# Moving scratch space and one search: a second normalisation that transposes in the attention's output bank, repeats looked for beside the shared layer, and slot tables in f16

## The chip, the cores and the metric

The kernel runs on one core of one Trainium2 chip. The metric is the device time of one execution in microseconds (us), median of three executions. A core has TensorE (PE in the profile, its weight loads PEld), VectorE (DVE), ScalarE (ACT), GpSimd (POOL) and SyncE (SP), each with its own instruction queue, in order; they wait for each other by counting semaphores. Matrix results land in PSUM, eight banks of 512 f32 columns in each of 128 partitions.

## The reference, cut to what matters

One transformer layer over 16 sequences of 128 tokens, 256 wide: cross attention with 32 heads of 8, then a mixture of 32 experts with a shared layer.

```python
x = x + attention(layernorm(x), ctx, rope positions) @ Wout + bout   # softmax over 128 keys, per batch
h = layernorm(x)
for each of 16 batches of 128 tokens:
    logits = h @ gate_w.T                     # 32 experts in 8 groups; top 3 groups, then top 6 experts
    w = 16 * topk(softmax(logits masked to the 3 groups), 6)
    slot = position of the token in its expert's queue, dropped from 48 on
    y = (silu(g) * u) @ w_down[e],  g, u = split(h[slot] @ w_gate_up[e])
    out = sum of w * y over the 6 experts + (silu(gs) * us) @ ws_down   # shared layer, 352 wide
x = x + out
```

## The kernel before, in words

**Attention** (function `attention`). Every engine runs the same loop over periods b = -3..16, each of eight steps g = 0..7. In period b it does the scores of batch b (`logits_k`, L716, and `logits_q`, L703, whose row maxima DVE takes at L590 and whose transposed maxima, L707, DVE copies at L597 and SP sends back into `qst` by a DMA), prepares batches b+1 to b+4, finishes the attention of o = b-1, and does the second normalisation of l = b-2. The order within a step is written out by hand for each engine.

PSUM in this stage: `SB` banks 0-1 and `STB` banks 2-3 hold scores, `OB` banks 4-5 the attention's output of a batch (`weigh_values`, L727, at g = 4 of period b and g = 0 of the next; transposed back at L735; divided by its sums in `normalise`, L603 and L606, which counts `attn_ok`), `M0` bank 6 and `M1` bank 7 are shared by many small products. Before the change the left half of `M0` takes in turn, within one period: the values' projection (L693), the transposed queries (L679, whole bank), the transposes of the second normalisation (`second.turn`, L236, at g = 4), and `project_out` (L749, at g = 6). The router's logits (`second.logits`, L252, at g = 6) go to the right half, where the attention's transposes (`transpose_attn`, L742) were before. ACT copies the transposed h as f16 (`second.high`, L241) and then the transposed attention (`attnT`, L511); DVE subtracts the f16 copy for a second f16 part (`second.low`, L245, at g = 5) and counts `hT_ok`. `project_out` waits for `attnT_ok` and for `hT_ok`, since it writes over what `low` reads. At g = 7 DVE waits for `project_out` (`wo_mm`), keeps the logits (L257), adds the residual (L623), then copies the maxima (L597), which PE needs before its next `logits_q`.

**Mixture** (function `mixture`). DVE routes (L1112 to L1158). The shared layer runs in four blocks k of 512 tokens: PE `up` (L184), three chunks each; ACT `gate` (L1039, L1041); a product by POOL (`gated`, L984), for the last block by DVE (L1172); PE `down` (L1261); ACT copies rows (`shared_rows`, L1047); POOL adds them (L989). POOL's queue also holds twelve gathers (`gather`, L994) by indirect DMA between these products. The slots' tokens come from 12 products of a place matrix with `tw[:, :, 0]` (`slot_tokens`, L1268) into `tpair` (L1165); `spread` (L1167) and `token_rows` (L1276, four products, ACT's copies at L1069) give every partition a row of all slots' tokens, `tokrow`.

Then 16 pairs of experts: PE `pair_up` (L1336), `pair_turn` (L1344), `pair_down` (L1354) and `combine` (L1366), the last two one and three pairs behind; DVE products (L1226), `matches` (L1212), `weighted` (L1219, L1221); ACT's silu and copies (L1078, L1082); POOL adds each pair's rows to the output in HBM by an indirect DMA (L1026). `slot_weights` (L1324), after the first `pair_up`, multiplies the place matrix with `tw[:, :, 1]`. `repeats` (L1193, 16 comparisons that also count, halves of eight) runs in DVE's queue at pairs 0 and 1, between `matches` and the next pair's product, and `destinations` follows it.

## Time and profile before

| | us |
|---|---|
| median of 3 executions (lowest, highest) | 381.58 (378.54, 383.33) |
| the profiled execution, time | 381.17 |
| the profiled execution, span of its instructions | 379.3 |

The profile is one execution. Busy times are by engine; an idle stretch ahead of an instruction is given in brackets with the instruction that ended it. A matmul in f32 stands as two records in the trace. Matmuls are pipelined, so the ends given for them are later than the start of the next: the pace of PE is read from start to start.

### The profile page before, as it was taken

The page shows a single profiled execution, that of the slowest core. Times are in us where ns is not written, and L with a number is a line of the kernel's source. Part 1 is how long each engine was busy: PE and PEld are TensorE (multiplying, and loading weights), DVE is VectorE, ACT ScalarE, POOL GpSimd, SP SyncE. Part 2 cuts the span into 40 slices and gives each one's busy share as a digit, 9 for nine tenths or more (in the row PEclk, how much of TensorE's full clock was granted, in tenths as well). Part 3 has the DMA queues.
Part 4 walks back from the last instruction along what each step waited for, and adds up shares of the span by engine and source line. Part 5 has one row for each costly group of instructions (what it writes and reads, how often), then busy time and mean ns, then how long its engine had stood idle before and what let it go on. Part 6 is the DMA issues. An engine that isn't in the chain of part 4 may idle for free. (4 is left out here: it accounts for less than half of the span.)

```text
span 379.3 us, 9060 instructions
## 1 busy us (share of the span) xinstructions
PE 314.9 (83%) x3150; PEld 217.6 (57%) x3150; DVE 231.3 (61%) x661; ACT 199.4 (53%) x388; POOL 164.3 (43%) x288
## 2 busy tenths in 40 slices
PE   0758997999889799989978778489998789799990
PEld 0446775777666577767756555246664575355550
DVE  4496686767776776777766653594933036743550
ACT  3236767777767587768674672543223441233330
POOL 5555552366325434643350011634488630144445
PEclk9978999999999999999999999789999899899997
DMA  7511104444434344541222100403032454771112
GB/s 177 167 35 37 38 17 122 111 136 128 134 96 129 127 126 115 136 124 48 59 74 79 38 14 16 129 6 86 0 104 79 115 173 146 210 229 20 18 18 20
DMA packets 32781, 34.48 MB, mean 91 GB/s; under 512 B 8887, under 2 KB 27104, under 8 KB 32736
## 3 DMA queue, kind: packets, MB, share of 16 engines
q1 hardware_dynamic: 22861, 20.52, 19.1%
q10 hardware_dynamic: 7251, 10.82, 9.9%
q0 software_dynamic: 2624, 2.56, 3.8%
q8 instruction: 26, 0.43, 0.5%
q14 instruction: 19, 0.16, 0.2%
HBM read 24.26 MB, written 6.34 MB: 81 GB/s over the span
## 5 line engine op out<-in xcount | busy, mean ns | idle before, releaser
L473 ACT ACTIVATE pw<-bank 128x512 f32<-128x512 f32 x128 | 76.9, 601 | 54.1 <-PE bank L727 35.4
L590 DVE TENSOR_REDUCE mx<-bank 128x4 f16<-128x512 f32 x128 | 87.2, 684 | 16.7 <-PE bank L703 16.5
L343 POOL TENSOR_TENSOR turned<-turned 128x256 f32<-128x256 f32 x30 | 21.1, 725 | 83.9 <-DVE turned L583 83.9
L703 PE MATMUL bank<-kz,qst 128*128 128x512 f16 x128 | 48.8, 383 | 8.4 <-issue 5.0
L716 PE MATMUL bank<-qst,kz 128*128 128x128 f16 x512 | 49.8, 220 | 2.6 <-DMA qst<-mxs 2.6
L716 PEld LDWEIGHTS bank<-qst,kz 128*128 128x128 f16 x512 | 37.3, 98 | 11.4 <-ACT pw L473 2.6
L1026 POOL DMA_INDIRECT out<-ac,dst x16 | 23.6, 1474 | 43.0 <-ACT ac L1082 32.1
L184 PE MATMUL bank<-hT,WSG 128*128 128x512 f16 (+1 forms) x144 | 35.2, 399 | 2.9 <-ACT ac L1041 1.6
L727 PE MATMUL bank<-pw,V 128*32 128x128 f32 x1024 | 34.7, 276 | 0.0
L727 PEld LDWEIGHTS bank<-pw,V 128*32 128x32 f32 x1024 | 25.9, 109 | 9.1 <-issue 8.4
L184 PEld LDWEIGHTS bank<-hT,WSG 128*128 128x128 f16 (+1 forms) x144 | 15.9, 113 | 18.8 <-issue 4.4
L597 DVE COPY mxs<-bank 8x128 f16<-8x128 f16 x64 | 13.2, 206 | 20.9 <-PE bank L707 20.9
L1261 PE MATMUL bank<-WSD,ac 128*128 128x256 f32 (+1 forms) x96 | 23.0, 396 | 3.2 <-POOL ac L984 3.2
L749 PE MATMUL bank<-WO,attnT 128*128 128x256 f32 x64 | 17.5, 397 | 7.8 <-DVE hT L245 7.8
L1261 PEld LDWEIGHTS bank<-WSD,ac 128*128 128x128 f32 (+1 forms) x96 | 19.0, 200 | 7.1 <-POOL ac L984 4.2
L216 POOL TENSOR_SCALAR nb<-mv 128x1 f32<-128x1 f32 x16 | 3.6, 224 | 44.8 <-DVE mv L211 44.6
L354 POOL TENSOR_TENSOR tokst<-turned,tokst 128x256 f16<-128x256 f32 x30 | 20.1, 670 | 4.4
L516 ACT COPY kT<-bank 128x1024 f16<-128x1024 f16 x16 | 16.3, 1018 | 8.5 <-PE bank L686 8.4
L703 PEld LDWEIGHTS bank<-kz,qst 128*128 128x128 f16 x128 | 12.5, 98 | 11.8 <-issue 11.5
L1336 PE MATMUL bank<-ring_gu,xbT 128*64 128x352 f32 x104 | 18.6, 478 | 0.7 <-ACT xbT L913 0.7
L1039 ACT ACTIVATE sg<-bank 128x512 f32<-128x512 f32 (+1 forms) x12 | 7.2, 596 | 21.5 <-PE bank L184 18.6
L749 PEld LDWEIGHTS bank<-WO,attnT 128*128 128x128 f32 x64 | 10.9, 189 | 13.1 <-ACT attnT L511 11.4
(191 smaller groups left out, 648.3 us busy)
## 6 DMA issues: line engine op xcount, KB each, us to landing
ring_gu<-in_L_ffn_w_gate_up ACTq DMA_DIRECT2D x18, 352.0 KB
kz<-kT SPq DMA_DIRECT2D x64, 64.0 KB, 2.0
ring_dn<-in_L_ffn_w_down ACTq DMA_DIRECT2D x9, 352.0 KB
ring_gu<-in_L_ffn_w_gate_up SPq DMA_DIRECT2D x8, 352.0 KB
X<-in_x SPq DMA_DIRECT2D x4, 512.0 KB, 7.4
table<-h SPq DMA_DIRECT2D x16, 128.0 KB, 1.8
out<-X SPq DMA_DIRECT2D x4, 512.0 KB, 3.1
ring_dn<-in_L_ffn_w_down SPq DMA_DIRECT2D x4, 352.0 KB
```

Source lines behind the costliest of these rows:

```text
L184: ins = pe.matmul(to[0:n, :], self.WSG[:, c, u, w * SHARED + a:w * SHARED + a + n], hT[:, v, c, 512 * k:512 * k + 512], start=(j == 0), st ...
L343: eng.tensor_tensor(rot[:, part], t1[:, part], t2[:, part], ALU.add).then_inc(rot_ok[w], 1)
L354: eng.tensor_tensor(tokst[m.par][:, w, :, a:a + HD], r, hi, ALU.subtract)
L473: act.activation(pw[g % 4][:, :], STB[g % 2][:, :], ACT.Exp, scale=SCALE).then_inc(exp_ok, 1)
L590: dve.tensor_reduce(mx[u // 2 % 2][:, u % 2:8:2], SB[u % 2][:, :].rearrange("p (j t) -> p j t", j=4), axis=AX.X, op=ALU.max, negate=True). ...
L703: pe.matmul(SB[u % 2][:, :], qst[m.par][:, u, :], kz[m.par][:, :, u, :], start=True, stop=True).then_inc(s_mm, 1)
L716: ins = pe.matmul(STB[g % 2][:, j * P:j * P + P], kz[m.par][:, j, g, :], qst[m.par][:, g, :], start=True, stop=True)
L727: ins = pe.matmul(OB[m.par][32 * j:32 * j + 32, (g % 4) * P:(g % 4) * P + P], V[m.par][:, a:a + SLOT], pw[g % 4][:, j * P:j * P + P], star ...
L749: ins = pe.matmul(M0[:, 0:D], attnT[:, c, :], WO[:, c, :], start=(c == 0), stop=(c == DK - 1))
L1026: pool.indirect_dma_start(out[0:T, :], bass.IndirectOffsetOnAxis(ap=dst[0:USED, k:k + 1], axis=0), ys[j][0:USED, :], None, bounds_check=T ...
L1261: ins = pe.matmul(DN[m % 2][:, 0:D], ac[k % 2][0:n, f, j * P:j * P + P], WSD[0:n, f, :], start=(f == 0), stop=(f == 2))
L1336: ins = pe.matmul(EB[k % 2][lane, 0:2 * INNER], xbT[:, c, e * CAP:e * CAP + LANE], ring.gu[place][:, e % 2, c, :], start=(c == 0), stop=(c ...
```

## The change

Three parts. In the attention, the second normalisation's transposes and logits move from `M0` to the bank of the attention's output of batch o (free once `normalise(o)` has read it): `turn` waits for `attn_ok` and no longer for the queries' copy; `project_out` no longer waits for `hT_ok`, and `project_v` no longer for `lg_ok`; `weigh_values` waits for `lg_ok`; ACT copies `attnT` ahead of `high`; `low` moves from g = 5 to g = 6 and `logits` with `keep_logits` to the end of g = 7. In the mixture, `token_rows` moves on PE from behind the third block's `down` to behind `up(3, 1)`, its copies on ACT to behind `gate(3, 1)`, and `repeats` on DVE from the pairs to between the last block's products. The place matrix and the slot tables become f16: the tokens as they are, the weights as two f16 parts (one product, one copy, one subtraction on DVE, 24 products on PE instead of 12).

```diff
@@ -504,11 +504,10 @@
...
                         act.wait_ge(attnT_mm, o.n + 1)
-                    if g == 5 and inside(l):
-                        second.high(act, l.n, M0[:, 0:D])
-                    if g == 5 and inside(o):
                         at_least(act, wo_mm, o.n)
                         act.copy(attnT[:, :, :], M0[:, D:2 * D].rearrange("p (c t) -> p c t", c=DK)).then_inc(attnT_ok, 1)
+                    if g == 5 and inside(l):
+                        second.high(act, l.n, OB[o.par][:, 0:D])
                     if g == 6 and inside(m2):
@@ -617,8 +616,6 @@
...
                         dve.wait_ge(wo_mm, o.n + 1)
-                        if inside(l):
-                            second.keep_logits(dve, l.n, M0[:, D:D + NE])
                         dve.wait_ge(x_biased, o.n + 1)
@@ -634,9 +631,10 @@
...
                         dve.bn_stats(st2[:, o.n, :], X[:, o.n, :]).then_inc(st2_ok, 1)
-                    if g == 5 and inside(l):
-                        dve.wait_ge(attnT_ok, l.n + 2)
-                        second.low(dve, l.n, M0[:, 0:D])
+                    if g == 7 and inside(l):
+                        second.keep_logits(dve, l.n, OB[o.par][:, D:D + NE])
+                    if g == 6 and inside(l):
+                        second.low(dve, l.n, OB[o.par][:, 0:D])
                     if g == 3 and inside(o):
@@ -688,7 +686,6 @@
...
                 at_least(pe, x1_ok, m.n - 2)
-                at_least(pe, second.lg_ok, m.n - 3)
                 pe.wait_ge(second.gwT_ok, 1)
@@ -722,6 +719,7 @@
...
                     at_least(pe, attn_ok, m.n - 1)
+                    at_least(pe, second.lg_ok, m.n - 2)
                 for j in range(4):
@@ -744,7 +742,6 @@
...
                 pe.wait_ge(attnT_ok, m.n + 1)
-                at_least(pe, second.hT_ok, m.n)
                 for c in range(DK):
@@ -795,16 +792,16 @@
...
                     if g == 4 and inside(l):
-                        pe.wait_ge(qst_ok, min(m1.n + 1, NB))
-                        second.turn(pe, l.n, M0, identf)
+                        pe.wait_ge(attn_ok, o.n + 1)
+                        second.turn(pe, l.n, OB[o.par], identf)
                     if g == 4 and inside(o):
...
                         project_out(o)
-                    if g == 6 and inside(l):
-                        second.logits(pe, l.n, M0[:, D:D + NE])
+                    if g == 7 and inside(l):
+                        second.logits(pe, l.n, OB[o.par][:, D:D + NE])
             periods(pe, period)
@@ -824,6 +821,7 @@
...
         wt = sb("wt", [P, NB, NE])
+        flags = [wt[:, i * NB // 2:(i + 1) * NB // 2, :].rearrange("p b e -> p (b e)").bitcast(F16) for i in range(2)]
         smx = sb("smx", [P, NB])
@@ -836,8 +834,10 @@
...
         io64 = sb("io64", [P, 2 * LANE])
-        place = sb("place", [P, R, 2 * LANE])
-        tw = sb("tw", [P, R, 2, NE])
+        place = sb("place", [P, R, 2 * LANE], F16)
+        tn = sb("tn", [P, R, NE], F16)
+        wf = sb("wf", [P, R, NE])
+        tw = sb("tw", [P, R, 2, NE], F16)
         xg = sb("xg", [P, R, ROW])
@@ -1061,12 +1061,12 @@
...
             gate(3, 1)
+            for g in range(NPAIR // GANG):
+                act.wait_ge(row_mm, g + 1)
+                act.copy(tokrow[:, GANG * g:GANG * g + GANG, :], TB[g % 2][:, :].rearrange("p (k l) -> p k l", k=GANG)).then_inc(row_ok, 1)
             shared_rows(2, 0)
...
             shared_rows(2, 1)
-            for g in range(NPAIR // GANG):
-                act.wait_ge(row_mm, g + 1)
-                act.copy(tokrow[:, GANG * g:GANG * g + GANG, :], TB[g % 2][:, :].rearrange("p (k l) -> p k l", k=GANG)).then_inc(row_ok, 1)
             shared_rows(3)
@@ -1154,7 +1154,7 @@
...
             own_r = own[:, :].unsqueeze(1).broadcast_to([P, R, NE])
-            dve.tensor_tensor(tw[:, :, 0, :], own_r, tok[:, :].unsqueeze(2).broadcast_to([P, R, NE]), ALU.mult).then_inc(tt_ok, 1)
+            dve.tensor_tensor(tn[:, :, :], own_r, tok[:, :].unsqueeze(2).broadcast_to([P, R, NE]), ALU.mult).then_inc(tt_ok, 1)
             dve.tensor_tensor(place[:, :, :], io64[:, :].unsqueeze(1).broadcast_to([P, R, 2 * LANE]),
@@ -1166,32 +1166,41 @@
...
                               tpair[:, :].unsqueeze(2).broadcast_to([P, NPAIR, P]), ALU.mult).then_inc(spread_ok, 1)
-            for f in range(3):
+            def gated(f):
                 n = FC[f][1]
...
                 dve.tensor_tensor(ac[1][0:n, f, :], ac[1][0:n, f, :], sg[(9 + f) % 2][0:n, :], ALU.mult).then_inc(ac3_ok, 1)
+
+            def repeats(half):
+
+                dve.wait_ge(wt_in, 16)
+                for k in range(NPAIR // 2 * half, NPAIR // 2 * half + NPAIR // 2):
+                    dve.wait_ge(row_ok, k // GANG + 1)
+                    later = tokrow[:, k:k + GANG - k % GANG, :].rearrange("p k l -> p (k l)")[:, LANE:]
+                    n = (GANG - k % GANG) * P - LANE
+                    at_least(dve, flag, k - 1)
+                    dve.tensor_scalar(flags[k % 2][:, 0:n], later, tpair[:, k:k + 1], None, ALU.is_equal, ALU.add,
+                                      accum_out=again[:, k:k + 1]).then_inc(flag, 1)
+            gated(0)
+            gated(1)
+            repeats(0)
+            gated(2)
+            repeats(1)
             for r in range(1, R, 2):
...
                 dve.wait_ge(xg_in[r], 16)
-            dve.tensor_tensor(tw[:, :, 1, :], own_r, xg[:, :, D:ROW], ALU.mult).then_inc(tw_ok, 1)
+            dve.tensor_tensor(wf[:, :, :], own_r, xg[:, :, D:ROW], ALU.mult).then_inc(tw_ok, 1)
+            dve.wait_ge(tw_ok, 1)
+            dve.tensor_copy(tw[:, :, 0, :], wf[:, :, :]).then_inc(tw_ok, 1)
+            dve.wait_ge(tw_ok, 2)
+            dve.tensor_tensor(tw[:, :, 1, :], wf[:, :, :], tw[:, :, 0, :], ALU.subtract).then_inc(tw_ok, 1)
...
                     step(dve.tensor_copy(wpair[rows, :], ZB[1][rows, w:NE:2]))
-
-            def repeats(half):
-
-                dve.wait_ge(row_ok, NPAIR // GANG)
-                dve.wait_ge(ac3_ok, 3)
-                for k in range(NPAIR // 2 * half, NPAIR // 2 * half + NPAIR // 2):
-                    later = tokrow[:, k:k + GANG - k % GANG, :].rearrange("p k l -> p (k l)")[:, LANE:]
-                    n = (GANG - k % GANG) * P - LANE
-                    at_least(dve, flag, k - 1)
-                    dve.tensor_scalar(sg[k % 2][:, 0:n // 2].bitcast(F16), later, tpair[:, k:k + 1], None, ALU.is_equal, ALU.add,
-                                      accum_out=again[:, k:k + 1]).then_inc(flag, 1)
@@ -1228,8 +1237,6 @@
...
                 matches(k)
-                if k < 2:
-                    repeats(k)
                 if k == 1:
@@ -1265,7 +1272,7 @@
...
                 for r in range(R):
-                    ins = pe.matmul(TB[0][:, 0:NE], place[:, r, :], tw[:, r, 0, :], start=(r == 0), stop=(r == R - 1))
+                    ins = pe.matmul(TB[0][:, 0:NE], place[:, r, :], tn[:, r, :], start=(r == 0), stop=(r == R - 1))
                 ins.then_inc(tt_mm, 1)
@@ -1299,12 +1306,12 @@
...
             up(3, 1)
+            token_rows()
             for m in tiles(2, 0):
...
                 down(m)
-            token_rows()
             for m in tiles(3):
@@ -1318,10 +1325,11 @@
...
-                pe.wait_ge(tw_ok, 1)
+                pe.wait_ge(tw_ok, 3)
                 pe.wait_ge(dn_ok, NB)
-                for r in range(R):
-                    ins = pe.matmul(ZB[1][:, 0:NE], place[:, r, :], tw[:, r, 1, :], start=(r == 0), stop=(r == R - 1))
+                for half in range(2):
+                    for r in range(R):
+                        ins = pe.matmul(ZB[1][:, 0:NE], place[:, r, :], tw[:, r, half, :], start=(r + half == 0), stop=(r == R - 1 and half == 1))
                 ins.then_inc(tw_mm, 1)
...
                 pe.wait_ge(xb_ok[w], R // 2)
```

## Rows read from the trace of the kernel before

**Rows 1.** The page: busy time of each engine; DVE's group of row maxima.

```profile
PE 314.9 (83%) x3150; PEld 217.6 (57%) x3150; DVE 231.3 (61%) x661; ACT 199.4 (53%) x388; POOL 164.3 (43%) x288
...
L590 DVE TENSOR_REDUCE mx<-bank 128x4 f16<-128x512 f32 x128 | 87.2, 684 | 16.7 <-PE bank L703 16.5
```

**Rows 2.** Stretches: length, busy by engine, granted clock (1.00 is full), DMA share, GB/s.

```profile
65.30:216.90 151.60, 135.56 (x1811) 102.69 (x1811) 107.86 (x259) 108.64 (x199) 63.21 (x132) 1.00 0.37 104
...
298.00:312.00 14.00, 10.99 (x53) 8.28 (x50) 3.20 (x13) 7.33 (x22) 5.74 (x9) 0.88 0.53 164
312.00:327.00 15.00, 11.63 (x82) 6.72 (x84) 11.26 (x51) 2.46 (x8) 0.00 (x0) 1.00 0.58 180
327.00:363.00 36.00, 36.00 (x258) 19.64 (x257) 16.20 (x45) 11.41 (x34) 16.26 (x11) 0.95 0.39 91
```

**Rows 3.** Waits from 60 to 240 us: who waited for whom, total, times, longest.

```profile
PE bank L749 <- DVE hT L245: 7.8, 14, 1.6
...
PE bank L716 <- DMA qst<-mxs: 2.6, 4, 0.9
```

**Rows 4.** Timeline of one attention period: start, duration, instruction, idle before it.

```profile
138.58 0.42 DVE L606 TENSOR_TENSOR attn<-bank,rec 128x256 f32<-128x256 f32 x1
...
139.09 0.44 PE L236 MATMUL bank<-identf,h 128*128 128x128 f32 x2
...
140.75 0.39 ACT L511 COPY attnT<-bank 128x256 f32<-128x256 f32 x1
...
141.07 0.38 PE L703 MATMUL bank<-kz,qst 128*128 128x512 f16 x1
...
141.17 0.42 DVE L245 TENSOR_TENSOR hT<-bank,hT 128x256 f16<-128x256 f32 x1 [0.19 <-ACT attnT L511]
...
141.75 1.10 PE L749 MATMUL bank<-WO,attnT 128*128 128x256 f32 x4 [0.29 <-DVE hT L245]
...
142.47 0.42 PEld L252 LDWEIGHTS bank<-gwT,hT 128*128 128x128 f16 x6
142.69 0.30 PE L252 MATMUL bank<-gwT,hT 128*128 128x32 f16 x6
...
142.84 0.38 PE L716 MATMUL bank<-qst,kz 128*128 128x128 f16 x4
...
143.12 0.38 PE L703 MATMUL bank<-kz,qst 128*128 128x512 f16 x1
...
143.33 0.39 PE L716 MATMUL bank<-qst,kz 128*128 128x128 f16 x4
...
143.89 0.38 PE L703 MATMUL bank<-kz,qst 128*128 128x512 f16 x1 [0.17 <-DVE mxs L597]
```

**Rows 5.** Timeline around the shared layer's last two blocks.

```profile
283.21 5.34 PE L184 MATMUL bank<-hT,WSG 128*128 128x512 f16 x24
...
284.15 2.29 DVE L1167 TENSOR_TENSOR xbT<-identf,tpair 128x2048 f16<-128x2048 f32 x1
...
284.59 2.69 POOL L994 DMA_INDIRECT xg<-table,toki  x1 [0.30 <-issue]
...
288.65 1.27 POOL L984 TENSOR_TENSOR ac<-ac,sg 96x512 f32<-96x512 f32 x1
...
290.01 0.60 ACT L1039 ACTIVATE sg<-bank 128x512 f32<-128x512 f32 x1 [2.92 <-POOL ac L984]
...
300.51 1.10 PE L1276 MATMUL bank<-xbT,ones 128*128 128x512 f16 x2 [2.05 <-ACT cum L1069]
...
301.40 6.58 PE L1261 MATMUL bank<-WSD,ac 128*128 128x256 f32 x24
```

**Rows 6.** Timeline of the first pairs on PE.

```profile
313.42 2.87 PE L1324 MATMUL bank<-tw,place 128*128 128x32 f32 x24
...
325.38 0.42 PE L1344 MATMUL bank<-identf,ac 128*88 128x128 f32 x2 [2.04 <-DVE ac L1226]
```

**Rows 7.** DVE's groups from 240 to 330 us: count, busy, mean ns, idle before.

```profile
L1193 DVE TENSOR_SCALAR_CACHE_REDUCE sg<-cum,tpair 128x448 f16<-128x448 f16 (+3 forms) x16 | 6.5, 474 | 0.0
```

## The prediction

> **What bounds the kernel now.** First the page's busy shares [rows 1]: PE is busy 83% of the span, no other engine over 61%, so PE is the engine to look at; but the share is a mean over stages, and the question in each stage is what PE still waits for. So I read busy time and clock by stretches next [rows 2]. Attention (65 to 217 us): PE is busy 135.6 of 151.6 at full clock, with short gaps. End of the shared layer (298 to 312): busy 11.0 of 14, and the clock is 0.88 on the mean. First expert pairs (312 to 327): busy 11.6 of 15, DVE 11.3, POOL nothing. The remaining pairs (327 to 363): PE never idle, clock 0.95 on the mean. Then, in the stretches with gaps, the waits and the order of instructions: [rows 3, 4] for attention, [rows 5] for the shared layer, [rows 6, 7] for the pairs. All sums below are made against the profiled execution, 381.17 us (span 379.3); the median of the three runs is 0.4 above it.
>
> **Attention, step by step.** PE waits 14 times, 7.8 us, ahead of L749 for DVE's `low` [rows 3]. One period [rows 4] shows this wait and a second one behind it, ahead of L703 for DVE's copied maxima. L703 starts at 141.07; L749 can only start at 141.75 because `low` ends at 141.59; `attnT` was ready at 141.14 and now comes ahead of `high` on ACT. With `hT_ok` gone from `project_out`, L749 follows L703 at once. The second gap: after L749 come six logits products, then DVE keeps the logits, adds the residual and copies the maxima, and the second L716 is followed by its L703 only 0.56 later (143.33 to 143.89). With the logits behind the maxima, DVE's copy comes earlier and that wait goes too.
>
> The new order from L703 to the L703 after next, by start to start [rows 4]: L703 0.21 (143.12 to 143.33), L749 0.94 (141.75 to 142.69), L716 with a transposed maximum 0.28 (142.84 to 143.12), L703 0.21, then L252. Its six weight loads took 0.42; behind the long f32 L749 they were nearly hidden (0.15 to the next start), behind L703 I charge them whole, 0.42. Then L716, at most 0.28. Sum 2.34, against 2.82 now (141.07 to 143.89): 0.48, say **0.5 us** a period. The bounds: nothing at all, if another wait takes the place, and 0.75 (both gaps without the charge). `low` moves behind the maximum of the first L703, which DVE can't begin before 141.45 and which takes 0.68 [rows 1], so `low` ends near 142.6, ahead of L252 at 141.07 + 0.21 + 0.94 + 0.28 + 0.21 = 142.7; `high` starts one copy later, 0.39, which that covers. If this cover fails, L252 and the next batch's L716 wait as long.
>
> The added waits: `turn` waits for `attn_ok`, with the group's scores queued behind it on PE and the exponentials on ACT behind these. DVE's product ends at 139.00, and L236 starts at 139.09 already, with `transpose_attn`, which needs the same count, right behind [rows 4]: no cost. `lg_ok` ahead of `weigh_values` is of the previous period's end, four steps old: no cost; as many waits are taken away in `project_v` and `project_out`.
>
> Thirteen full periods (14 such waits less the one of the batch with no successor): 13 x 0.5 = 6.5. That last one waited 1.6 [rows 3]; `attnT` must still come after its exponential, so I count half of it, 0.75. In the last period the logits of batch 14 now stand behind a shared up-projection, at the stage's very end, where nothing covers them: +0.35 (0.42 at most). Attention: **-6.9 us** (0 to -10).
>
> **Shared layer.** `slot_tokens` was 24 f32 records; L1324, of the same form, took 2.87 [rows 6], and as 12 f16 products, at 0.07 a weight load (0.42 for six [rows 4]), it takes 0.84: 2.0 saved, but that doesn't reach the end, as the third block's `down` has to wait for POOL's product, done at 289.92 [rows 5]. What the earlier place of `token_rows` does is worse than it looks. PE reaches it about 2 us ahead of today, near 286.6 (283.21 + 5.34 - 2.0, [rows 5]), does two products, and the third waits for ACT's first row copy. On ACT that stands behind `gate(3, 1)`, which starts at 290.01 because POOL's product is late [rows 5]; two activations and a copy of as many columns, some 0.55 each from start to start (an estimate from the 0.60 of this row), put the first copy at 291.7, the second at 292.2. So PE stands from about 287 to 291.7, and two `down` pairs and `up(3, 2)`, which could begin at 289.9, begin at 292.3. They took until 298.46 less the two products then in front of the wait, about 7.9: they end at 300.2.
>
> On the other side, today PE waits 2.05 us for the row copies until 300.51, and L1261's last block starts at 301.40 and takes 6.58 [rows 5], since the clock stood at 1.2 GHz for part of it after that wait: 12% of 14 us, 1.7 us lost [rows 2]. A stand of 4.7 us will bring the clock down as a wait of 2.05 did, so I move this 1.7 ahead instead of striking it: the two `down` pairs end at 301.9, the last block takes 6.58 - 1.7 = 4.9 to 5.2, and PE is through at about 307.1, against 307.98: **-0.9 us**. Bounds: -2.6 (no fall of the clock) to +2 (a fall twice as long). The f16 weight split adds a copy and a subtraction to DVE, at most 0.56 each, while PE does the first `pair_up`: about nothing.
>
> A row on the moved `repeats`: POOL's gather of 284.59 took 2.69 and ended 0.84 after DVE's `spread`, which ran from 284.15 to 286.44 [rows 5]; some DVE work holds POOL's gathers. By the Trainium skill ("SBUF — State Buffer", "Who interferes with whom") this is an exclusive hold by a DVE instruction with two SBUF inputs or in a two-port mode, and the form of `tensor_scalar` that also writes its accumulator is not among them; the trace agrees for `spread`, and no row here has that form beside a gather. By that rule the sum stays as it is; by the opposite it would be the third rival below. I cost it at nothing because POOL's gathers then wait for nothing new, and with a price in the rival if not.
>
> **Pairs.** `repeats` is 16 comparisons, 6.5 us [rows 7], with nothing on PE to fill it: at 325.38 a `pair_turn` has waited 2.04 for DVE's product behind them [rows 6]. PE was idle 15 - 11.63 = 3.4 in this stretch [rows 2]; that goes. `slot_weights` falls from 2.87 to 24 x 0.07 = 1.7, or to 1.3 at L716's pace of four products in 0.22 to 0.28; I take 1.5: -1.4. DVE's own queue without `repeats` has 11.3 - 6.5 = 4.8 us of work in these 15, so it is not late next; PE is. And without that wait the clock's fall after it, 5% of 36 us, 1.8, has no cause. Sum 3.4 + 1.4 + 1.8 = 6.6, taken as **-6.5 us** (-3 to -8). The pairs after that are PE's own work, and the tail of scatters follows the last pair at the same distance.
>
> **Sum.** 381.17 - 6.9 - 0.9 - 6.5 = 366.9; I give **367 us**.
>
> **The rivals.** (1) Another wait takes the attention's place. PE already waits four times, up to 0.9, for the DMA that returns the maxima [rows 3], and a shorter period gives that DMA less room between DVE's copy and L716. For it: the period can't be shorter than this transfer allows. Against: four times in thirteen periods, and its start moves ahead with DVE's copy. Then attention gives 1 instead of 6.9: 372.8. (2) The pairs don't come earlier, as something else (weights, destinations) is late next: only `slot_weights` counts, 1.4 for 6.5: 372.0. Against: DVE's remaining 4.8 us. (3) The shared layer loses: `repeats` hold the gathers for half their 6.5 us, or the clock stays low through the section, and PE is through 4 us later: 381.17 - 6.9 + 4 - 6.5 = 371.8. (4) Slower than before: `turn` now stands behind `normalise` on PE, and if DVE, whose work between L590 and the next period now runs without pause, gets there late, all of PE's queue stands. Each us of lateness costs 13 us; it decides from 14.3/13 = 1.1 us a period; at 2 us the time is 366.9 + 26 = 393. Against: the 0.09 us between the two today, and DVE's idle time (107.9 busy of 151.6 [rows 2]).
>
> **How the numbers follow.** Forecast 0.58, (1) 0.2, (2) 0.08, (3) 0.1, (4) 0.04. The low end, 362, has attention at -9.5, the shared layer at -2.6 and the pairs at -7; the high end, 373.5, takes in rivals 1 to 3. A change of under 2% (7.6 us) can hardly be told from none here: 374 is that line. Faster by more: 0.87, the forecast, most of rivals 1 to 3; within 2%: 0.09, their combinations; slower: 0.04.
>
> **What would show it.** Attention: L749 right behind L703 with no wait for L245, L252 behind the second L703. Shared layer: PE idle at about 287 to 291.7 (less the attention's gain) in the middle of L1276, the clock down after it, no wait ahead of the last L1261. Pairs: L1324 at about 1.5, no gap at `pair_turn`, clock 1.00. I am wrong if L749's wait is replaced by one ahead of L236, L716 or L703, if the pairs still wait for DVE, or if gathers stretch beside L1193's successor.

## The result and the profile after

| | median, us (lowest to highest) | ratio to before, 95% interval | profiled execution, span |
|---|---|---|---|
| before, same chip | 381.49 (378.54 to 383.33) | 1 | 379.3 |
| changed | 359.91 (357.65 to 361.63) | 0.944 [0.936, 0.952] | 359.0 |

The change gives 21.6 us; 14.3 were forecast (367, range 362 to 373.5), so the time lies below the range. Run again in two of the groups of experiments below, the changed kernel took 364.32 and 361.48, which is 16.2 and 18.1 us less than the kernel before beside it (0.961 and 0.957, both above the interval of the table). So that interval does not hold the spread from group to group, and some of the 21.6 may be luck.

In the kernel after, the line numbers have moved: `project_out` is L746 (was L749), `logits_q` L700 (L703), `logits_k` L713 (L716), `slot_weights` L1332 (L1324), `pair_up` L1344, `pair_turn` L1352, `token_rows` L1283 (L1276), `repeats` L1182 (L1193), `down` L1268 (L1261), the last normalisation's aggregate still L211.

The page's first rows, of after, against [rows 1]: 20.3 us less span, of which PE's busy time holds 9.9 (314.9 to 305.0); what went is idle time, the work that f16 saves, and time at the low clock.

```profile
PE 305.0 (85%) x3138; PEld 213.3 (59%) x3138; DVE 231.3 (64%) x663; ACT 197.8 (55%) x388; POOL 163.8 (46%) x288
...
L589 DVE TENSOR_REDUCE mx<-bank 128x4 f16<-128x512 f32 x128 | 87.3, 686 | 21.6 <-PE bank L700 21.4
```

Stretches of after. The columns are those of [rows 2]; the first runs from the second `project_out` to the fourteenth, as the first of [rows 2] does.

```profile
65.92:205.57 139.65, 132.34 (x1812) 103.02 (x1811) 105.84 (x259) 107.35 (x200) 63.93 (x133) 1.00 0.41 114
...
279.30:283.00 3.70, 3.66 (x11) 2.77 (x12) 3.52 (x17) 1.84 (x4) 2.96 (x3) 0.61 0.46 122
...
299.00:314.00 15.00, 14.92 (x126) 7.71 (x124) 9.41 (x29) 4.47 (x14) 3.06 (x2) 1.00 0.81 229
314.00:341.00 27.00, 27.00 (x202) 14.68 (x201) 12.43 (x34) 8.86 (x26) 12.89 (x9) 1.00 0.42 93
```

The attention's stretch is 12 us shorter for the same work (151.60 to 139.65), the first pairs leave PE 0.08 us idle in 15 instead of 3.4, and the clock no longer falls in the pairs. The new low stretch (0.61) lies in the shared layer.

To split the 20.3 us exactly I take the last BATCH_NORM_AGGREGATE (L211), the end of the attention, in both traces: 238.70 before, 226.13 after. **Attention: -12.57. Mixture: -7.73** (140.60 to 132.87).

The waits of after in the attention (60 to 224 us), against [rows 3]: `project_out` no longer waits for `low`; the wait for the returned maxima is no longer than it was (2.3 against 2.6), and nothing new has come.

```profile
PE bank L700 <- issue: 4.3, 4, 1.6
...
PE bank L713 <- DMA qst<-mxs: 2.3, 5, 0.6
...
PE bank L746 <- ACT attnT L508: 0.7, 1, 0.7
```

One period of after, the steps of [rows 4].

```profile
167.91 0.42 DVE L605 TENSOR_TENSOR attn<-bank,rec 128x256 f32<-128x256 f32 x1
...
168.42 0.44 PE L236 MATMUL bank<-identf,h 128*128 128x128 f32 x2
...
170.40 0.38 PE L700 MATMUL bank<-kz,qst 128*128 128x512 f16 x1
...
170.62 1.03 PE L746 MATMUL bank<-WO,attnT 128*128 128x256 f32 x4
...
171.43 0.41 DVE L245 TENSOR_TENSOR hT<-bank,hT 128x256 f16<-128x256 f32 x1
171.48 0.39 PE L713 MATMUL bank<-qst,kz 128*128 128x128 f16 x4
...
171.76 0.38 PE L700 MATMUL bank<-kz,qst 128*128 128x512 f16 x1
...
171.96 0.23 PEld L252 LDWEIGHTS bank<-gwT,hT 128*128 128x128 f16 x6 [0.15 <-issue]
171.99 0.30 PE L252 MATMUL bank<-gwT,hT 128*128 128x32 f16 x6
...
172.14 0.38 PE L713 MATMUL bank<-qst,kz 128*128 128x128 f16 x4
...
172.44 0.38 PE L700 MATMUL bank<-kz,qst 128*128 128x512 f16 x1
```

From L700 to the one after next: 0.22 + 0.86 + 0.28 + 0.23 + 0.15 + 0.30 = 2.04, against 2.82 before and 2.34 forecast. The undisturbed period, from `project_out` to `project_out`, is 12.15 before and 11.37 after: 0.78 less, as 2.82 to 2.04 says. `turn` (L236) starts 0.09 after DVE's product ends: its new wait costs nothing.

The shared layer of after, against [rows 5].

```profile
269.38 3.59 DVE L1167 TENSOR_TENSOR xbT<-identf,tpair 128x2048 f16<-128x2048 f32 x1
269.54 1.27 POOL L984 TENSOR_TENSOR ac<-ac,sg 128x512 f32<-128x512 f32 x1
270.97 2.84 POOL L994 DMA_INDIRECT xg<-table,toki  x1 [0.16 <-issue]
...
277.72 0.60 ACT L1039 ACTIVATE sg<-bank 128x512 f32<-128x512 f32 x1 [5.25 <-POOL ac L984]
...
279.34 1.10 PE L1283 MATMUL bank<-xbT,ones 128*128 128x512 f16 x2 [4.97 <-ACT cum L1066]
...
280.23 3.74 PE L1268 MATMUL bank<-WSD,ac 128*128 128x256 f32 x12
...
280.51 0.41 DVE L1182 TENSOR_SCALAR_CACHE_REDUCE wt<-cum,tpair 128x192 f16<-128x192 f16 x1
280.67 0.95 POOL L994 DMA_INDIRECT xg<-table,toki  x1 [0.30 <-issue]
...
286.40 7.96 PE L1268 MATMUL bank<-WSD,ac 128*128 128x256 f32 x36
```

PE stands 4.97 us inside `token_rows`, behind ACT's `gate(3, 1)`, as forecast; the clock is at half for most of the next 3.7 us; the last blocks of `down` run without a wait.

The first pairs of after, against [rows 6].

```profile
299.31 0.56 DVE L1197 TENSOR_TENSOR tw<-wf,tw 128x384 f16<-128x384 f32 x1
...
299.92 0.77 PE L1332 MATMUL bank<-tw,place 128*128 128x32 f16 x24
...
301.95 0.42 PE L1352 MATMUL bank<-identf,ac 128*88 128x128 f32 x2
```

`slot_weights` takes 0.77, and `pair_turn` has no wait.

### The profile page after: what moved, and what is told of

Same layout as the page of the kernel before. It is cut to its first block and busy times, and to the rows that moved or that the text cites. A ratio compares the mean times of both kernels' runs of the same rounds, so it can differ in the third digit from the quotient of the medians.

```text
span 359.0 us, 9034 instructions
## 1 busy us (share of the span) xinstructions
PE 305.0 (85%) x3138; PEld 213.3 (59%) x3138; DVE 231.3 (64%) x663; ACT 197.8 (55%) x388; POOL 163.8 (46%) x288
## 5 line engine op out<-in xcount | busy, mean ns | idle before, releaser
L589 DVE TENSOR_REDUCE mx<-bank 128x4 f16<-128x512 f32 x128 | 87.3, 686 | 21.6 <-PE bank L700 21.4
L700 PE MATMUL bank<-kz,qst 128*128 128x512 f16 x128 | 48.3, 379 | 6.4 <-issue 5.9
L713 PE MATMUL bank<-qst,kz 128*128 128x128 f16 x512 | 49.3, 219 | 2.3 <-DMA qst<-mxs 2.3
L713 PEld LDWEIGHTS bank<-qst,kz 128*128 128x128 f16 x512 | 36.8, 97 | 11.7 <-ACT pw L473 2.6
L1268 PE MATMUL bank<-WSD,ac 128*128 128x256 f32 (+1 forms) x96 | 22.5, 392 | 1.3 <-POOL ac L984 1.3
L1268 PEld LDWEIGHTS bank<-WSD,ac 128*128 128x128 f32 (+1 forms) x96 | 19.0, 198 | 4.7 <-POOL ac L984 1.8
L1039 ACT ACTIVATE sg<-bank 128x512 f32<-128x512 f32 (+1 forms) x12 | 7.2, 597 | 21.6 <-PE bank L184 16.3
L1344 PE MATMUL bank<-ring_gu,xbT 128*64 128x352 f32 x104 | 18.3, 472 | 0.7 <-ACT xbT L913 0.7
L670 PE MATMUL bank<-WQ,xcT 128*128 128x256 f32 x64 | 18.2, 411 | 0.0
L704 PE MATMUL bank<-identh,mx 128*128 128x128 f16 x64 | 14.1, 221 | 4.3 <-DVE mx L589 3.7
L984 POOL TENSOR_TENSOR ac<-ac,sg 128x512 f32<-128x512 f32 (+1 forms) x9 | 11.3, 1267 | 13.8 <-ACT ac L1041 13.6
```

What stands on the lines that cost most here:

```text
L589: dve.tensor_reduce(mx[u // 2 % 2][:, u % 2:8:2], SB[u % 2][:, :].rearrange("p (j t) -> p j t", j=4), axis=AX.X, op=ALU.max, negate=True). ...
L670: ins = pe.matmul(M1[:, 0:D], xcT[m.par][:, c, :], WQ[:, c, :], start=(c == 0), stop=(c == DK - 1))
L700: pe.matmul(SB[u % 2][:, :], qst[m.par][:, u, :], kz[m.par][:, :, u, :], start=True, stop=True).then_inc(s_mm, 1)
L713: ins = pe.matmul(STB[g % 2][:, j * P:j * P + P], kz[m.par][:, j, g, :], qst[m.par][:, g, :], start=True, stop=True)
L1268: ins = pe.matmul(DN[m % 2][:, 0:D], ac[k % 2][0:n, f, j * P:j * P + P], WSD[0:n, f, :], start=(f == 0), stop=(f == 2))
L1344: ins = pe.matmul(EB[k % 2][lane, 0:2 * INNER], xbT[:, c, e * CAP:e * CAP + LANE], ring.gu[place][:, e % 2, c, :], start=(c == 0), stop=(c ...
```

## The experiments

Each profile is one execution, and the attention turned out to vary by up to 4 us between executions of one kernel. So besides the time I read two things from each trace that vary less: the undisturbed period of the attention (short period), and, from the aggregate (L211) on, the mixture's points: first transposes, first `pair_up`, second `pair_up`, first and thirteenth z copies (ACT's 128x256 copies of a pair's rows to `ac`, one a pair). The first transposes are PE's of the gathered rows (L1323 in the kernel after, L1316 before). "13 periods" runs from the first `project_out` to the fourteenth.

| kernel | median us (range) | ratio [95%] | short period | 13 periods | mixture, to the end |
|---|---|---|---|---|---|
| before | see below | 1 | 12.15 | 165.21 | 140.60 |
| changed | 359.91 (357.65 to 361.63) | 0.944 [0.936, 0.952] | 11.37 | 152.51 | 132.87 |
| attention_only | 369.51 (368.18 to 371.95) | 0.966 [0.960, 0.971] | 11.37 | 155.88 | 141.38 |
| mixture_only | 375.35 (373.88 to 377.57) | 0.981 [0.975, 0.986] | 12.15 | 166.87 | 132.59 |
| no_wait_for_low | 373.81 (369.08 to 374.71) | 0.971 [0.962, 0.980] | 11.69 | 160.05 | 140.10 |
| logits_late | 381.2 (376.96 to 384.07) | 0.998 [0.992, 1.002] | 11.84 | 166.34 | 141.04 |
| changed_again | 364.32 (362.38 to 365.07) | 0.961 [0.952, 0.970] | 11.37 | 155.91 | 131.88 |
| f32_tables | 363.31 (361.37 to 364.8) | 0.960 [0.952, 0.969] | 11.37 | 153.27 | 135.31 |
| repeats_in_pairs | 364.41 (363.49 to 365.29) | 0.963 [0.954, 0.971] | 11.37 | 152.73 | 135.12 |
| copies_first | 357.62 (354.99 to 359.98) | 0.942 [0.932, 0.951] | 11.37 | 152.52 | 131.60 |
| all_early | 359.06 (356.22 to 362.01) | 0.952 [0.942, 0.962] | 11.37 | 153.00 | 129.47 |
| weights_later | 383.73 (381.6 to 384.79) | 1.016 [1.006, 1.025] | 11.37 | 147.84 | 133.03 |
| changed_third | 361.48 (360.63 to 363.48) | 0.957 [0.947, 0.966] | 11.37 | 152.32 | 134.91 |
| before_loads_in_mixture | 376.39 (373.15 to 379.4) | 0.983 [0.973, 0.994] | 12.15 | 163.16 | 140.32 |
| changed_loads_in_mixture | 357.63 (356.36 to 359.3) | 0.936 [0.927, 0.946] | 11.37 | 148.58 | 132.83 |
| early_and_loads | 354.23 (353.78 to 354.39) | 0.928 [0.920, 0.936] | 11.37 | 149.72 | 129.78 |

The experiments stand in four groups (runs 1 to 4, 5 to 8, 9 to 11, 12 to 14), each on a chip of its own with the kernel before beside it, which took 380.73, 380.54, 379.54 and 382.75 us; each ratio is to that one. The points of before and changed are those of the two profiles above.

**1 and 2: each half alone.** attention_only is the kernel before with the attention's edits, mixture_only the changed kernel with the old attention.

> The attention's edits alone on the kernel before; the mixture as before. Theory A (the price of the attention was taken from one short period, and the logits were charged too much): a period without a late DMA falls from 12.15 to 11.37 us as in the changed kernel, one with a late DMA by 1.1, sum 12 to 14 less 1 at the ends, so about 369 us. Rival B (half of the attention's gain in the two profiles was a luckier execution, with fewer late DMAs): short periods fall by 0.8 but the whole time only to about 374 us. The prediction's own term (6.9 us) would give 374.6 us.

> The mixture's edits alone (repeats, rows of tokens, f16 tables); the attention as before. Theory A: 7.5 to 8 us less than before, about 373.7 us, the stage from the last statistics to the end 132.9 us as in the changed kernel against 140.6 before. Rival B, where the mixture would have to hold what the attention doesn't: about 367 us. The prediction's terms (0.9 and 6.5) give 374.1 us.

The halves are additive: 0.966 x 0.981 = 0.947, and the change has 0.944. The attention gives 11.2 us, the mixture 5.4 by time, where 7.5 to 8 were expected, and 8.0 by its own stretch (140.60 to 132.59; its attention's 13 periods were 1.7 us longer in that execution). The attention half is the larger, and the one whose term was too small.

**3 and 4: the two steps of the attention alone.** no_wait_for_low moves the transposes to the other bank and takes away the wait ahead of `project_out`, with `attnT` first on ACT; logits and `keep_logits` keep their place in the order, but use the other bank too. logits_late moves only those two, to the end of step 7 and the other bank.

```diff
 no_wait_for_low, on before
-                        second.turn(pe, l.n, M0, identf)
+                        second.turn(pe, l.n, OB[o.par], identf)
-                at_least(pe, second.hT_ok, m.n)
 logits_late, on before
-                    if g == 6 and inside(l):
-                        second.logits(pe, l.n, M0[:, D:D + NE])
+                    if g == 7 and inside(l):
+                        second.logits(pe, l.n, OB[o.par][:, D:D + NE])
```

> Half of the attention's edits on the kernel before: the second normalisation transposes in the output's bank, the output projection doesn't wait for the f16 remainder, the attention's copy goes first on ACT; the logits stay behind the projection at step 6 and DVE keeps them ahead of the residual, as before. Theory A: the first wait alone, 0.47 us in a short period and up to 0.8 in one with a late DMA, 7 to 8 us in all, about 374 us; a short period takes 11.7 us, and the wait of the scores for the copied maxima stays at 0.17. Rival (the two waits are one: what the first gives back the second takes): a short period stays at about 12.1 and the time at 380 us.

> The other half: the logits move to the end of step 7, into the output's bank, and DVE keeps them last; transposes, waits and copies stay as before, so the wait ahead of the output projection stays. Theory A (the logits cost PE 0.15 us at either place): the second wait, 0.34 us a period, goes, a short period takes 11.8 us, 4 to 5 us in all, about 377 us. Rival (the prediction's charge of 0.42 for the logits in the new place): 0.07 us a period, about 380.5 us.

Waits of no_wait_for_low in the attention: the one for `low` is gone, the one for the maxima's copy stays, as its logits are still in front of it.

```profile
PE bank L713 <- DMA qst<-mxs: 3.2, 5, 0.9
PE bank L700 <- DVE mxs L596: 1.8, 11, 0.2
```

Waits of logits_late: the reverse.

```profile
PE bank L702 <- issue: 8.0, 5, 2.8
PE bank L749 <- DVE hT L245: 7.6, 14, 1.6
```

The short period falls by 0.46 and by 0.31, and by 0.78 with both: two waits in a row on one engine, whose prices add. The 0.31 decides what logits_late asked: with the prediction's charge for the logits it would have been 0.07. The whole time doesn't follow so simply, and the 377 expected for logits_late missed: by 13 x 0.31 it has 4 us less in short periods, but its median is that of the kernel before, and in its profiled execution the 13 periods are no shorter (166.34), because seven long ones, four of them with a wait of 1.4 to 2.8 us ahead of L702 ("issue"), took it back. That execution was its longest of ten (384.07), so how much the others gave back isn't shown. What the long ones are is the question of runs 10 and 12 to 14.

**5: the changed kernel again**, as the base of its group, and 11, changed_third.

> The changed kernel once more, on the chip of the next three, to measure them against it: 0.944 of the time before (0.936 to 0.952), about 360 us. Theory A also expects its short attention periods at 11.37 again, and its periods with a late DMA to differ from the first profile's by up to 1.5 us each.

> The changed kernel once more, as the base for the two others: the short periods at 11.37, the mixture 132 to 133 us from its start to the end, and a time of 359 to 365, which depends on how many of the attention's periods come out long.

364.32 and 361.48 against 359.91: the first missed the 360 expected, and the second's mixture (134.91) the 132 to 133. The attention's 13 periods were 155.91 and 152.32 in the profiled executions, and the mixture's end 131.88 and 134.91. A difference of under 4 us between two kernels in the table is not read from the times below, but from the points of the trace.

**6 and 7: one mixture edit undone.** f32_tables has the changed kernel's order with f32 tables; repeats_in_pairs has the f16 tables with `token_rows` and `repeats` in their old places.

```diff
 f32_tables, on changed
-        place = sb("place", [P, R, 2 * LANE], F16)
+        place = sb("place", [P, R, 2 * LANE])
-                for half in range(2):
-                    for r in range(R):
-                        ... tw[:, r, half, :] ...
+                for r in range(R):
+                    ... wf[:, r, :] ...
 repeats_in_pairs, on changed
-            repeats(0)
-            repeats(1)
                 matches(k)
+                if k < 2:
+                    repeats(k)
-            token_rows()
             for m in tiles(2, 0):
                 down(m)
+            token_rows()
```

> The changed kernel with the place matrix and both slot tables in f32 again, 12 products in place of 24 and no split. Theory A: the slot weights take 2.8 us of TensorE instead of 0.77, less 0.15 that TensorE now waits for the split: 1.95 us later at the second pair, and the slot tokens' extra 2.3 us vanish in the wait for the first row copy; about 362 us. The prediction's term would be 1.4 us. Rival (TensorE has no slack ahead of the tokens' rows): 4.2 us, 364 us.

> The changed kernel with the repeats again in VectorE's queue at pairs 0 and 1, the tokens' rows and their copies at the old places; f16 tables and the attention kept. Theory A: 4.7 us of TensorE's waits at pairs 1 and 2 come back, 1.7 of the clock after them, and 1.0 at the end of the shared layer: about 367 us, with two waits of pair_turn and a clock under 1.00 in the pairs. The prediction's terms give 0.9 + 3.4 + 1.8 = 6.1. Rival (the f16 weights alone removed TensorE's lateness and VectorE is no longer waited for): within 2 us of the changed kernel.

f32_tables, a stretch, and two PE rows; the columns as above.

```profile
300.00:305.00 5.00, 5.00 (x26) 2.23 (x27) 1.97 (x10) 0.69 (x2) 0.00 (x0) 0.66 0.47 150
```

```profile
297.97 2.87 PE L1326 MATMUL bank<-wf,place 128*128 128x32 f32 x24
300.76 2.47 PE L1338 MATMUL bank<-ring_gu,xbT 128*64 128x352 f32 x8
```

repeats_in_pairs: the wait of [rows 6] is back on `pair_turn`.

```profile
305.68 0.42 PE L1352 MATMUL bank<-identf,ac 128*88 128x128 f32 x2 [0.56 <-DVE ac L1233]
310.35 0.42 PE L1352 MATMUL bank<-identf,ac 128*88 128x128 f32 x2 [2.06 <-DVE ac L1233]
311.46 0.39 PE L1374 MATMUL bank<-WSG,WSD 128*128 128x256 f16 x2 [0.69 <-DVE WSG L1228]
```

From the first `pair_up` to the thirteenth z copy: changed 46.49; f32_tables 50.02 (+1.95 in `slot_weights`, +1.59 in a fall of the clock to 0.66, in the 5 us behind it, which wasn't expected); repeats_in_pairs 50.10 (+3.57, the wait). With both undone, five executions ran the old mixture: 52.03 in logits_late and before_loads_in_mixture, 53.65 and 53.66 in before and no_wait_for_low, 54.62 in attention_only. The lowest is the sum of the two prices, 46.49 + 1.95 + 3.57 = 52.01; what the others have on top is the clock, as two stretches of 6 us from the wait of 2.04 on show, of before and of logits_late:

```profile
325.00:331.00 6.00, 4.93 (x24) 2.40 (x25) 3.96 (x13) 1.19 (x4) 1.57 (x1) 0.73 0.64 187
```

```profile
329.45:335.45 6.00, 4.92 (x34) 2.51 (x36) 4.42 (x13) 1.80 (x5) 1.57 (x1) 1.00 0.78 218
```

So the same wait brought the clock down in three executions and not in two, nor behind the 2.06 of repeats_in_pairs, where the expectation had it at under 1.00. The clock's 1.8 us of the prediction is a cost that some executions pay, and the profile of before was one of them.

By time neither kernel is slower than changed_again of their group (363.31 and 364.41 against 364.32), whose attention was 3 us longer in the profiled execution; the prices are those of the points. The other half of the expectation for repeats_in_pairs missed as well: 1.0 us was to come back at the end of the shared layer. Counted from POOL's first gather, its first transposes came at 28.49, those of f32_tables at 28.43 and of changed at 28.41. So the new place of the rows has no gain of its own there; it makes room for `repeats`, and that gain lies in the pairs.

**8 and 9: the row copies first.** The 4.97 us stand came from ACT's order, so copies_first has ACT copy the rows ahead of `gate(3, 1)`. all_early also moves each half of `repeats` one product ahead, and the split of the weights ahead of the `place_rows`.

```diff
 copies_first, on changed
-            gate(3, 1)
             for g in range(NPAIR // GANG):
                 act.wait_ge(row_mm, g + 1)
                 act.copy(...).then_inc(row_ok, 1)
+            gate(3, 1)
 all_early, besides
             gated(0)
+            repeats(0)
             gated(1)
-            repeats(0)
+            repeats(1)
             gated(2)
-            repeats(1)
```

> The changed kernel with ACT's copies of the tokens' rows ahead of the gate of the last block's second chunk, instead of behind it. Theory A: TensorE no longer stands 5 us in the middle of the rows' four products (the gate waits for POOL behind three gathers, the copies don't have to); the two blocks after it start at POOL's product, 2.6 us earlier, and the end of the shared layer comes about 2.4 us earlier, held then by POOL's additions: about 357.5 us. Rival (the end of the shared layer is set by POOL's gathers and additions anyway): no gain, 360 us.

> The changed kernel with the copies of token_rows ahead of gate(3, 1) (as in copies_first), and in DVE's queue each half of repeats one product earlier and the split of the weights ahead of the place_rows additions. If what is left between the shared layer and the pairs is PE's own work, this gives no more than copies_first gave against the changed kernel, 0 to 0.3 us from the start of the mixture to the last pair (about 123.6 us for the last z copy, against 123.8 in the changed kernel). The rival, that DVE's order there still holds PE (slot_weights waited 0.15 us for the split, and in copies_first PE waited 1.99 us for POOL's product), gives 0.5 to 2 us more, 121.6 to 123.1.

PE in copies_first:

```profile
276.67 0.88 PE L1283 MATMUL bank<-xbT,ones 128*128 128x512 f16 x2 [0.46 <-ACT cum L1065]
279.53 4.46 PE L1268 MATMUL bank<-WSD,ac 128*128 128x256 f32 x12 [1.99 <-POOL ac L984]
```

The stand falls to 0.46, but the next block of `down` waits 1.99 for POOL's product, with the clock down after that too. Counted from POOL's first gather, which started 39.4 to 39.7 or 41.1 to 41.4 us after the aggregate in the different executions, the transposes came at 28.41, 28.44 and 29.64 in changed, changed_again and changed_third, 26.58 in copies_first, 26.63 in all_early. So the copies give 1.8 or more, where 2.4 were expected. Of all_early's further steps only the split shows: second `pair_up` 2.03 behind the first instead of 2.17. Of its rival's 0.5 to 2 us this is 0.15, and the rest of its lead is copies_first's: the forecast for it (0 to 0.3) holds against copies_first's own order, and not for the z copy's absolute point (121.61, not 123.6), as the gathers started 1.9 earlier in this execution.

The same count shows a spread of the changed kernel itself: its first `down` block after the stand took 3.74 in changed and, in changed_third, the row below. The clock stayed at half longer in the second: 1.2 us of difference in executions of one program. Of the six executions with this order and f16 tables, the transposes came at 28.4 in two (changed, changed_again) and at 29.3 to 29.6 in four (mixture_only, weights_later, changed_third, changed_loads_in_mixture).

```profile
280.80 4.95 PE L1268 MATMUL bank<-WSD,ac 128*128 128x256 f32 x12
```

**10: the weights out of the attention.** ACT issues 27 loads of expert weights in periods 2 to 10. weights_later has SP issue them after its last period.

```diff
-                    if g in (1, 4, 6) and 2 <= b.n < 2 + RESIDENT:
-                        ring.load_first(act, b.n - 2, (1, 4, 6).index(g))
             periods(sp, period)
+            for pair in range(RESIDENT):
+                for part in range(3):
+                    ring.load_first(sp, pair, part)
```

> The changed kernel with the 27 loads of the first nine expert pairs' weights taken out of the attention's periods 2 to 10 (ACT issued them) and issued by SP after its last period. It asks what makes some periods 1 to 2 us longer than 11.37: there SP's four kz copies take 3.0 to 3.7 us instead of 2.46 and PE waits for them. If these transfers collide with the experts' weights, the long periods of batches 2 to 10 go (periods 3 to 9 at 11.37 to 11.7), those at the two periods in which the shared layer's weights are loaded stay, and the attention ends 2 to 4 us earlier; the nine loads may then come back as a delay behind the attention. The rival, that the long periods have another cause (the order of work on PE and SP alone), keeps the same pattern: 2 to 3 of the periods 3 to 9 at 12 us or more.

The thirteen periods, from `project_out` to `project_out`:

```
before         13.64 12.14 12.16 12.88 13.17 13.94 12.15 12.15 12.89 12.16 12.29 13.30 12.34
changed        12.86 11.38 11.37 11.75 11.79 11.52 11.44 12.02 12.06 11.37 11.37 12.22 11.36
changed_third  11.56 11.38 11.37 13.34 13.02 11.37 11.69 12.06 11.74 11.37 11.38 10.89 11.15
weights_later  11.31 11.37 11.37 11.98 11.38 11.37 11.37 11.38 11.42 11.37 11.37 11.12 11.03
```

All but one are short: with the experts' weights away, the long periods of batches 2 to 10 are gone but for the fourth (11.98). Part of the expectation missed: the periods with the shared layer's weights are short too here, so in the changed attention those loads alone don't make a long one. The stretch from the second to the thirteenth period, and what is left of the waits in it:

```profile
63.75:189.25 125.50, 122.35 (x1676) 96.06 (x1674) 97.13 (x239) 99.50 (x184) 63.01 (x130) 1.00 0.18 48
```

```profile
PE bank L701 <- issue: 1.2, 2, 0.6
PE bank L705 <- DMA kz<-kT: 0.6, 1, 0.6
```

The Trainium skill ("DMA: Bandwidth & Descriptors", "Issuing engines are not separate DMA queues") says that transfers begun by different engines run on the same DMA engines and interleave. The trace agrees: in changed_third's two periods of 13 us SP's slowest `kz` copy took 4.6 and 3.8 us to land, in weights_later never over 3.3. That PE's time in the long periods is the wait for these copies is argued and not shown: the profile puts most of it down to "issue", and with a copy of 2.9 us weights_later still has a period of 11.37.

The time rose all the same, by 22 us against changed_third beside it: the end of the attention waits for SP's issues, which take until 246.3.

```profile
246.87 0.18 DVE L211 BATCH_NORM_AGGREGATE mv<-st 128x2 f32<-128x6 f32 x1 [26.35 <-PEq L261]
```

**12 to 14: the loads in the mixture**, four pairs at its start, five behind the store of the router's weights; on before, on changed and on all_early.

```diff
             sp.dma_start(out[T:T + CAP, :], zero[0:CAP, :]).then_inc(zero_in, 16)
+            for pair in range(4):
+                for part in range(3):
+                    ring.load_first(sp, pair, part)
             sp.wait_ge(wt_ok, 1)
             sp.dma_start(table[:, D:ROW]...).then_inc(wt_in, 16)
+            for pair in range(4, RESIDENT):
+                ...
```

> The kernel before, with the 27 loads of the first nine expert pairs' weights issued by SP in the mixture (four pairs at its start, five behind the store of the router's weights) instead of in the attention's periods 2 to 10. If the long periods come from these transfers, all the attention's periods come out near 12.15, the attention ends 3 to 6 us earlier than in the kernel before, and the difference between this and the changed attention is 0.78 a short period, 13 x 0.78 = 10. The rival, that the wait ahead of project_out makes the periods long by itself, leaves several periods at 12.8 or more. If the loads fit beside the shared layer, whose DMA share is small, the time falls by the same 3 to 6 us; if they delay the gathers or the weights of the first pair, less.

> The changed kernel with the same move of the loads. Periods near 11.37 throughout, the attention's end 3 to 5 us earlier than in the changed kernel; mixture at 132.5 from start to end if the loads fit there, and 355 to 359 as the time. Against before_loads_in_mixture the ratio of times then gives the change without the long periods: 13 x 0.78 = 10 in the attention and 8 in the mixture, 18 us. By the rival the difference stays at the 21 that it is with the loads in the attention.

> all_early with the same move of the loads: both gains if they are independent, 4 us from the attention and 1.5 to 2.5 from the row copies, repeats and weight split ahead: 353 to 357. If the nine loads hold the gathers (which end 3 to 5 us later then), the second gain is lost: 357 to 360.

changed_loads_in_mixture has periods of 11.1 to 11.6 with one of 12.21, and the mixture doesn't suffer (132.83). Between the two kernels with the loads moved lie 376.39 - 357.63 = 18.8 us, where 18 were expected and the change has 21.6, 16.2 and 18.1 with the loads in place; the executions spread by 3 to 6 us, so this agrees with 18 and doesn't exclude 21. Half of the expectation failed: in before_loads_in_mixture the eight periods 2, 3 and 6 to 11 are 12.1 to 12.3, but 4, 12 and 13 stay long (13.62, 13.20, 14.24). Two of its PE rows there, and its waits for `low`:

```profile
196.14 0.38 PE L701 MATMUL bank<-kz,qst 128*128 128x512 f16 x1 [1.35 <-issue]
...
209.09 0.49 PE L701 MATMUL bank<-kz,qst 128*128 128x512 f16 x1 [1.11 <-issue]
```

```profile
PE bank L747 <- DVE hT L245: 7.2, 14, 1.6
```

Its profiled execution was its longest, 379.4. Why its fourth period and its last two, with the shared layer's loads, are long, and the last two of changed_loads_in_mixture aren't, stays open; so in the old attention the weights' part in the long periods is shown only for some of them.

early_and_loads is the fastest kernel here: 354.23, 0.928 of before, with 47 GB/s beside the attention instead of 114 and no stretch of the pairs below full clock.

```profile
60.00:210.00 150.00, 142.96 (x1989) 111.36 (x1986) 114.09 (x281) 116.19 (x216) 65.96 (x137) 1.00 0.18 47
...
297.00:340.00 43.00, 42.98 (x322) 23.40 (x318) 22.02 (x62) 14.31 (x42) 17.75 (x12) 1.00 0.51 128
```

## Why the prediction was wrong: the attention's term

By its own steps, on the two profiled executions (381.17 and 360.8):

| step | forecast | measured |
|---|---|---|
| 13 full periods | -6.5 | -12.70 (165.21 to 152.51) |
| last two periods | -0.75 | -1.40 (18.95 to 17.55) |
| start of the first, and end | 0, +0.35 | +1.39, +0.14 |
| shared layer, to the first `pair_up` | -0.9 | -1.08 |
| pairs, first `pair_up` to thirteenth z copy | -6.5 | -7.16 |
| the rest | 0 | +0.51 |

**The step that failed: "Sum 2.34, against 2.82 now: 0.48, say 0.5 us a period", times 13.** The mechanism was right, order and waits came as written, and two sizes in it were off: the charge for the logits, which is shown, and the wait of a mean period, which is in part argued. The step measured 0.78 a short period, over the upper bound of 0.75 too.

First, the logits. "Its six weight loads took 0.42 ... behind L703 I charge them whole." They took 0.15 from L252 to the next start in the new place, as in the old; their loads (0.23 after, 0.42 in [rows 4]) begin under `logits_q` now, and logits_late shows the same by itself (0.31 a period, where the charge left 0.07). That is 0.27 of the 0.30 between 2.34 and 2.04; the other 0.08 is `project_out`, 0.86 instead of 0.94, less 0.05 on three other steps. 13 x 0.30 = 3.9, or 3.6 against the 6.5, which had taken 0.48 as 0.5. The duration of weight loads in a row where they are themselves hidden is no price for where they'd be in the open; I had the lower bound (0.15) in the same row and took the upper.

Second, I took the period of [rows 4], one with a wait of 0.29 ahead of L749, for all thirteen. [rows 3] says 7.8 us in 14 waits, and this row was in front of me: less the last of 1.6, priced by itself, it is 6.2 in thirteen, 0.48 each; in most long periods of before it is 0.50 to 0.62. 13 x (0.48 - 0.29) = 2.5. 13 x 0.78 = 10.1, and the other 2.6 of the 12.70 come from the long periods, which the changed kernel has too, but with 4.7 us in all above its short ones, where before has 7.3. The two figures agree, but the length of the long periods varies: with the loads in place they add 4.5 to 8.1 us in eight executions of the changed attention (152.3 to 155.9 us for the thirteen) and 7.3 and 8.9 in two of the old. So how much of the 2.6 is the change, and how much the draw of the two profiles, stays open. no_wait_for_low and logits_late show the 0.46 and 0.31 that make up the 0.78, and runs 10 and 13 that most long periods are the weights' doing in the changed kernel; in before that is shown for some of them.

**Where it was right.** The two waits and their order; `low` under cover (171.43 + 0.41 ends before L252 at 171.99); `turn`'s added wait without cost. The stand in `token_rows`: 273.77 to 279.34, its cause (ACT's `gate(3, 1)`), the fall of the clock behind it, no wait ahead of the last `down`. The small gain there (0.9 forecast, 1.08 measured) is partly luck: counted from the first gather, the first transposes came at 29.7 to 30.0 in five executions of the old mixture, and in the six of the new order at 28.4 in two and 29.3 to 29.6 in four, whose fall of the clock cost some 3.4 us in place of 1.7 (an estimate from the granted clock of these stretches); that is a gain of 1.2 to 1.6 or of 0 to 0.7. And "2.0 saved, but that doesn't reach the end" holds with the new order alone: repeats_in_pairs, with f16 tables and the rows at their old place, has its transposes at 28.49. The Trainium skill ("SBUF — State Buffer", "Who interferes with whom") excepts the accumulating form of `tensor_scalar` from what holds GpSimd; the trace agrees: the gather at 280.67 took 0.95 beside `repeats`, as without it.

**Where it was right with another share.** In the pairs, -1.4 for `slot_weights` were -1.95 (0.77 against 1.5 forecast, less 0.15 for the split, which I'd put at nothing); the idle 3.4 were 3.54; the clock's 1.8 was 1.67. That last one is luck of the profile: behind the same wait the clock fell in three executions of the old mixture and stayed full in two, so the forecast read one draw as a fixed cost.

**The rivals.** (1) No new wait: L713's for the maxima is 2.3 against 2.6. (2) `pair_turn` has none. (3) The gathers are not held, the shared layer gained. (4) L236 starts 0.09 after DVE's product. The time lies on the far side of the forecast from all four: none of them named that the gain could be larger, and the attention's bound, -10, was the gaps of one short period.

## What to carry to other kernels

Price a wait by the group of all its occurrences (7.8 in 14, less the last, which is another case), not by the one period whose timeline one reads, and price a moved instruction by the distance to the next start, with its weight loads at both their hidden and their open cost. Where the same loop has short and long periods, list all of them first: the long ones have another bound (here they go for the most part when the prefetches go), and a wait removed in the short ones may be given back there, as in logits_late. A fall of the clock behind a wait is to be counted in several executions before it is put into a sum. Prefetches belong where the DMA engines are idle: moved from the attention (114 GB/s with the loads, 47 without) to the start of the mixture, the nine pairs' weights still came in time, and that with the row copies ahead gave 354.23, where the changed kernel's three medians are 359.91 to 364.32.

## What the runs showed of the hardware that I had not expected

- 24 f16 products of 32 columns, each with its own 128x128 weights, took 0.70 from L1332 to the next start: 0.029 us each. I had 0.07 from six loads under a longer instruction.
- DVE's `spread` took 2.29 in before and 3.59 where POOL's product (1.27) started 0.16 behind it; the difference, 1.30, is about the product's length. By the Trainium skill ("SBUF — State Buffer", "Who interferes with whom"), a DVE instruction with two SBUF inputs contends with a GpSimd instruction that reads SBUF, and the trace agrees: in f32_tables POOL's product had ended before, and `spread` took 2.29. Of the two it was `spread`, which had begun first, that took longer; the product kept its 1.27.
- After the 5 us stand PE's clock differed in executions of one program: 0.61 on the mean over the next 3.7 us in changed, 0.50 over the next 4.1 us in changed_third; the 12-product `down` block behind it took 3.74 and 4.95.
- Behind one and the same wait of 2.04 us in the old mixture the clock stood at 1.00 over the next 6 us in logits_late and at 0.73 in before: a fall of the clock behind a wait can come in one execution and not in the next.
